# Masks, counting row and chunk operands of a graph network's VectorE work in PSUM

### What is the reference?

```python
h = node_features @ enc_W + enc_b
for l in range(3):
    cat = concatenate([h[src], h[dst], edge_features], axis=-1)
    m = relu(cat @ msg_W1[l] + msg_b1[l]) @ msg_W2[l] + msg_b2[l]
    agg = segment_sum(m, dst, num_segments=n_nodes)
    gi, gh = agg @ gru_Wih[l] + gru_bih[l], h @ gru_Whh[l] + gru_bhh[l]
    r, z = sigmoid(gi_r + gh_r), sigmoid(gi_z + gh_z)
    n = tanh(gi_n + r * gh_n)
    h = (1 - z) * n + z * h
y = x + relu(h @ ro_W1 + ro_b1) @ ro_W2 + ro_b2
out = (y - mean(y)) / sqrt(var(y) + 1e-5)
```

### Which lines change?

Once at the start, the counting row 0 to 97 is copied into PSUM, where the one-hot compare now reads it. Once in four steps the masks of the group are copied from SBUF (bf16) into PSUM (f32), where the mask instruction reads them. Tanh writes into the PSUM bank of the n gate, the difference of the GRU goes there too, and the last layer's residual sum stays in its PSUM bank. The sums of step k-1 stand before the mask of step k, and the one-hot compares of the next group stand between mask and fold. All new PSUM operands lie in banks that were in use.

```diff
+        spots_ps = sum_ps[:, 256:256 + HOT]
+        masks_ps = sum_ps[:, 384:384 + GROUP * 2 * EDGE_TILES]
...
-                    nc.scalar.activation(n_hi[HID:128, 0:w], npre[:, 0:w], ACT.Tanh, bias=bias_in[:, l:l + 1]).then_inc(n_ready, 1)
+                    nc.scalar.activation(n_ps[HID:128, 0:w], npre[:, 0:w], ACT.Tanh, bias=bias_in[:, l:l + 1]).then_inc(n_ready, 1)
...
-                nc.vector.tensor_tensor(hot_all[n % 2][:], first, iota_f[:].unsqueeze(1).to_broadcast([128, GROUP * BLOCKS, HOT]), ALU.is_equal)
+                nc.vector.tensor_tensor(hot_all[n % 2][:], first, spots_ps.unsqueeze(1).to_broadcast([128, GROUP * BLOCKS, HOT]), ALU.is_equal)
...
+
+            def drop_masked(k):
+
+                m = k % STEPS
                 dve.wait_ge(joined, k + 1)
+                if k % GROUP == 0:
+                    group_masks = masks[:, BLOCKS * m:BLOCKS * (m + GROUP)].rearrange("p b j g -> p (b j g)")
+                    nc.vector.tensor_copy(masks_ps, group_masks).then_inc(masks_in, 1)
+                    dve.wait_ge(masks_in, k // GROUP + 1)
                 runs = both.rearrange("p (f e) -> p f e", f=HID)
-                edge_masks = masks[:, BLOCKS * m:BLOCKS * (m + 1)].rearrange("p b j g -> p (b j g)").unsqueeze(1).to_broadcast([128, HID, 2 * EDGE_TILES])
+                edge_masks = masks_ps[:, k % GROUP * 2 * EDGE_TILES:(k % GROUP + 1) * 2 * EDGE_TILES].unsqueeze(1).to_broadcast([128, HID, 2 * EDGE_TILES])
                 nc.vector.scalar_tensor_tensor(runs, runs, 0.0, edge_masks, ALU.max, ALU.mult).then_inc(masked, 1)
...
-                    nc.vector.tensor_tensor(diff[:, 0:w], state[HID:128, here], n_hi[HID:128, 0:w], ALU.subtract).then_inc(gru, 1)
+                    nc.vector.tensor_tensor(n_ps[0:HID, 0:w], state[HID:128, here], n_ps[HID:128, 0:w], ALU.subtract).then_inc(gru, 1)
                     dve.wait_ge(gru, g0 + 4)
-                    nc.vector.tensor_tensor(zdiff[HID:128, 0:w], zr[0:HID, 0:w], diff[:, 0:w], ALU.mult).then_inc(gru, 1)
+                    nc.vector.tensor_tensor(zdiff[HID:128, 0:w], zr[0:HID, 0:w], n_ps[0:HID, 0:w], ALU.mult).then_inc(gru, 1)
                     dve.wait_ge(gru, g0 + 5)
-                    nc.vector.tensor_tensor(state[HID:128, here], n_hi[HID:128, 0:w], zdiff[HID:128, 0:w], ALU.add).then_inc(gru, 1)
+                    nc.vector.tensor_tensor(state[HID:128, here], n_ps[HID:128, 0:w], zdiff[HID:128, 0:w], ALU.add).then_inc(gru, 1)
...
+                    ys = pq_ps[0:p, 0:4 * HID].rearrange("p (j f) -> p j f", j=4)
+                    nc.vector.tensor_tensor(ys, ys, x_rows[0:p], ALU.add).then_inc(norm, 1)
...
+                dve.wait_ge(enc_staged, ENC_PAIRS)
+                nc.vector.tensor_copy(spots_ps, iota_i[:]).then_inc(in_psum, 1)
...
                             keep(k - 1, bases[(m - 1) % GROUP])
-                        fold(k)
-                        if m % GROUP == 0:
-                            bases = group_bases(dve, mybir.EngineType.DVE, m // GROUP)
+                        drop_masked(k)
                         if m % GROUP == 1 and k // GROUP + 1 < LAYERS * GROUPS:
                             make_hot(k // GROUP + 1)
                         if m % GROUP == 2 and k // GROUP + 1 < LAYERS * GROUPS:
                             make_hot_t(k // GROUP + 1)
+                        fold(k)
+                        if m % GROUP == 0:
+                            bases = group_bases(dve, mybir.EngineType.DVE, m // GROUP)
                         for c, j in chunk_stages(m):
                             fast_chunk(l, c, j)
```

More of the change, by code:

```diff
@@ L236, in build @@
         counted = sem("counted")
+        in_psum = sem("in_psum")
+        masks_in = sem("masks_in")
         enc_in = sem("enc_in")
@@ L1248, in fast_chunk @@
                     dve.wait_ge(xr_in, c * 16 + 16)
-                    nc.vector.tensor_tensor(y[0:p], pq_ps[0:p, 0:4 * HID].rearrange("p (j f) -> p j f", j=4), x_rows[0:p], ALU.add).then_inc(norm, 1)
+                    ys = pq_ps[0:p, 0:4 * HID].rearrange("p (j f) -> p j f", j=4)
+                    nc.vector.tensor_tensor(ys, ys, x_rows[0:p], ALU.add).then_inc(norm, 1)
                     dve.wait_ge(norm, n0 + 1)
-                    nc.vector.tensor_reduce(ysum[0:p], y[0:p], AX.X, ALU.add).then_inc(norm, 1)
+                    nc.vector.tensor_reduce(ysum[0:p], ys, AX.X, ALU.add).then_inc(norm, 1)
                     dve.wait_ge(norm, n0 + 2)
@@ L1254, in fast_chunk @@
                     dve.wait_ge(norm, n0 + 3)
-                    nc.vector.tensor_tensor(yc[0:p], y[0:p], ymean[0:p].unsqueeze(2).to_broadcast([p, 4, HID]), ALU.subtract).then_inc(norm, 1)
+                    nc.vector.tensor_tensor(yc[0:p], ys, ymean[0:p].unsqueeze(2).to_broadcast([p, 4, HID]), ALU.subtract).then_inc(norm, 1)
                     dve.wait_ge(norm, n0 + 4)
@@ L1279, in _ @@
                 dve.wait_ge(prepared, 5)
+                dve.wait_ge(in_psum, 1)
                 make_hot(0)
```

### What did one profiled run look like?

One profiled execution on the slowest core, in us unless ns is written; L12 is line 12 of the kernel. 1 busy time (PEld: TensorE's weight loads), 2 busy tenths in 40 slices (PEclk: granted clock), 3 DMA queues, 4 the chain that ended last, 5 costly groups with the idle time before them and its releaser, 6 DMA issues.

```text
span 6724.0 us, 31883 instructions
## 1 busy us (share of the span) xinstructions
PE 2906.5 (43%) x8612; PEld 1825.4 (27%) x8612; DVE 3940.9 (59%) x4549; ACT 347.2 (5%) x529; POOL 5070.2 (75%) x5016
## 2 busy tenths in 40 slices
PE   4444444444444444444444444434444444444444
PEld 3222222222222222222222222222222222222222
DVE  4666666666666555555555555555555665566556
ACT  1000000000000000000000000000000000000001
POOL 5777777777777677777777777767777777777776
PEclk6666666656666655555556555666566655655555
DMA  5222211212221121112222211212111122121211
GB/s 139 49 48 49 49 49 48 48 48 49 49 49 48 44 49 48 46 46 48 48 48 48 48 48 48 48 46 48 48 48 48 43 49 48 48 49 48 48 48 36
DMA packets 359503, 335.46 MB, mean 50 GB/s; under 512 B 97985, under 2 KB 263395, under 8 KB 358889
## 3 DMA queue, kind: packets, MB, share of 16 engines
q0 software_dynamic: 160224, 164.84, 11.1%
q1 hardware_dynamic: 181615, 149.25, 8.3%
q10 hardware_dynamic: 17474, 19.25, 1.0%
HBM read 310.11 MB, written 22.83 MB: 50 GB/s over the span
## 4 chain that ended last, share of the span: by engine, by line
POOL 74%; issue 23%; DMA 1%; PE 1%; DVE 1%; ACT 0%; SPq 0%; ACTq 0%; DVEq 0%; POOLq 0%
POOL p_src L598 74%; DMA q_tab<-p_src 1%; DVE pre L1198 0%; PE bank L765 0%; PE bank L629 0%; PE bank L766 0%; DVE folds L1210 0%; ACT p_src L828 0%; DMA p_src<-p_tab,idx_all 0%; DVE p_src L1195 0%; PE bank L752 0%; PE bank L773 0%; DMA q_tab<-stage 0%; PE bank L777 0%; DVE n_hi L1234 0%
## 5 line engine op out<-in xcount | busy, mean ns | idle before, releaser
L598 POOL DMA_INDIRECT p_src<-p_tab,idx_all x4983 | 5044.4, 1012 | 1621.4 <-issue 1517.7
L1195 DVE TENSOR_TENSOR p_src<-pre_ps,p_src 128x512 f32<-128x512 f32 x624 | 431.5, 692 | 2579.9 <-DMA p_src<-p_tab,idx_all 2571.6
L752 PE MATMUL bank<-hot,folds 128*128 128x96 f32 x2496 | 658.1, 412 | 2195.9 <-DVE folds L1210 2195.9
L752 PEld LDWEIGHTS bank<-hot,folds 128*128 128x128 f32 x2496 | 529.5, 294 | 2363.4 <-DVE folds L1210 2307.6
L735 PE MATMUL pre_ps<-w_edges,msg 128*128 128x512 f32 x1248 | 1116.8, 994 | 36.0 <-DMA windows_sb<-q_tab 35.9
L1205 DVE SCALAR_TENSOR_TENSOR pre<-pre,rel 128x1024 f32<-128x1024 f32 x624 | 775.8, 1243 | 21.3
L1210 DVE TENSOR_REDUCE folds<-pre 128x256 f32<-128x1024 f32 x624 | 753.2, 1207 | 0.1
L1198 DVE TENSOR_TENSOR pre<-p_src,hott_ps 128x1024 f32<-128x1024 f32 x312 | 585.2, 1876 | 10.6
L1198 DVE TENSOR_TENSOR pre<-p_src,bank 128x1024 f32<-128x1024 f32 x312 | 583.2, 1869 | 10.6
L749 PE MATMUL bank<-hot,counts 128*33 128x97 bf16 x832 | 98.9, 261 | 990.5 <-DVE folds L1210 990.5
L765 PE MATMUL bank<-state,gate_w 128*128 128x468 f32 x324 | 273.5, 944 | 493.0 <-ACT chunk_sum L909 344.0
(11 more groups left out here) (134 smaller groups left out, 1506.9 us busy)
## 6 DMA issues: line engine op xcount, KB each, us to landing
p_src<-p_tab,idx_all POOLq DMA_INDIRECT x4983, 2.4
pick<-rel_tab SPq DMA_DIRECT2D x156, 384.0 KB, 4.5
msg<-in_edge_k SPq DMA_DIRECT2D x156, 256.0 KB
windows_sb<-q_tab SPq DMA_DIRECT2D x624, 48.0 KB
p_tab<-stage ACTq DMA_DIRECT2D x52, 117.0 KB
q_tab<-stage ACTq DMA_DIRECT2D x52, 117.0 KB
state<-in_x_t ACTq DMA_DIRECT2D x1, 3159.0 KB, 19.3
p_tab<-p_src SPq DMA_DIRECT2D x13, 234.0 KB
```

Source lines behind the costliest of these rows:

```text
L598: pool.indirect_dma_start(out=p_src[r][0:rows, t, :], out_offset=None, in_=p_tab[l][0:NODES, :], in_offset=bass.IndirectOffsetOnAxis(ap=id ...
L752: last = nc.tensor.matmul(fold_ps, folds[:, b, :], hot_all[n % 2][:, s * BLOCKS + b, 1:WINDOW + 1], start=(b == 0), stop=(b == BLOCKS - 1))
L1195: nc.vector.tensor_tensor(rows, edge_ps[k % 2], rows, ALU.add).then_inc(with_edge, 1)
```

### How long did it take before?

| What | Value |
|---|---|
| time, median of three runs | 6687.03 us |
| the profiled execution, its time and span | 6725.76 us, 6724.0 us |
| GpSimd busy | 5070.2 us, 75% |
| VectorE busy | 3940.9 us, 59% |
| TensorE busy (matmuls) | 2906.5 us, 43% |
| chain that ended last | GpSimd 74%, issue 23% |
| L1205, the mask, x624 | 775.8 us, mean 1243 ns |
| L1169, the one-hot compare, x156 | 150.6 us, mean 965 ns |
| L1180, the compare for the transposed one-hot, x156 | 115.7 us, mean 742 ns |
| L1195, idle ahead of it, ended by a gather | 2571.6 us |

### Faster or slower?

Faster: a run takes 3.2% less time than it did.

The changed kernel takes 6470.08 us (median of eight runs, 6466.89 to 6474.26) where the kernel before takes 6682.83 us (median of eight, 6667.46 to 6701.64): a ratio of 0.9682, 95% interval 0.967 to 0.9694. The span of the profiled execution falls from 6724.0 to 6466.7 us.

A forecast was written before the change was run, and what follows sets the result against it. GpSimd's back-to-back row gathers were taken to set the time. From 6687 us, 286 us of gather lengthening came off and 45 us was allowed for what is left: about 6446 us, range 6405 to 6520 us.

The forecast's parts named there:

- GpSimd sets the time: GpSimd issues 4983 row gathers back to back, with 1517.7 us of issue gaps; VectorE only follows, waiting for rows.
- a gather starting under a two-operand SBUF instruction waits for its end: Gathers starting during VectorE's mask or one-hot compare stretch to 1.98 or 1.73 us; under the join, one PSUM operand, 0.95 us.
- the sum, 6687 - 286 + 45: Whole-kernel time of 6687 us, less 286 us of gather lengthening, plus 45 us allowed for what is left: about 6446 us.
- The 286 us: Gather lengthening on the path: GpSimd busy 5044.4 us, against 4759 us with all 4983 gathers at the 0.955 us median.
- The split: Of the gather lengthening, about 122 us to the compare's 156 runs, most of the remaining 164 us to the mask.
- The allowance of 45 us: Lengthening left after the change: the other compare of 0.74 us, the last layer's squares and products, the new mask copies.
- the order only moves work into idle time: On VectorE, the order of sums, mask and fold only moves work into its idle time; no gain or cost given.
- The fear that it is the instruction and not the place of its operands: The later mask could stop a gather in each of 624 steps, 312 us, about 6835 us; slower by over 0.3%: 0.03.

### Why was the prediction right, and where its sum was off?

The main cause of the gain, 3.2% in the first runs and 1.6% when both kernels ran once more, is that GpSimd's gathers, which run one after the other and set the time, no longer stand still while VectorE runs instructions with both operands in SBUF. In the first pair of profiled executions the gathers are busy 257.9 us less and the span is 257.3 us shorter, in the second pair 106.6 and 103.5 us. With the masks alone copied into SBUF and not PSUM the kernel took 6538.57 us, where the kernel before took 6533.25 us in that set of runs: the gain is gone, and 314 gathers are stopped again. With the new order alone and all operands in SBUF it took 6561.48 us, 0.36% more than the kernel before.

- That GpSimd sets the time was right. In eight traces the span less the gathers' busy time lies between 1677 and 1685 us, and VectorE's idle time before the edge sums only shrinks by what the gathers save (2571.6 us to 2309.3 us waiting for rows).
- That a gather starting under a two-operand SBUF instruction waits for its end, and one under an instruction with a PSUM operand does not, was right. All 126 gathers that started 0.05 to 0.15 us into the mask were stopped before, and none of 63 after. The Trainium skill says so in "SBUF — State Buffer", section "Who interferes with whom": a VectorE instruction with two SBUF inputs contends with a GpSimd instruction that reads SBUF (the gathers read their indices there), one with at most one such input does not unless it runs in a mode that takes both of VectorE's port pairs. The trace agrees, with 126 stopped against none.
- The step that failed is the sum, 6687 - 286 + 45: the time before, less what the gathers took above their median of 0.955 us, plus an allowance for what would be left of that. The 286 us were read from a profiled execution of 6725.76 us and taken from a median of other runs, 39 us lower. The net fall of 241 us is near the 257 us that the profiled span fell, but the timed medians fell by 212.8 us. How many gathers the kernel before stops depends on a few hundredths of a microsecond, and it took 6683, 6533 and 6561 us in three sets of runs, while the changed kernel took 6470 and 6454 us. The lengthening of one trace should have been taken from the span of that trace: 6724.0 - 286 + 45 is 6483 us, 16 us above the changed kernel's span of 6466.7 us. The forecast of 6446 us came within 24 us of the 6470.08 us measured partly by luck: the base was 39 us too low for the trace, the allowance 17 us too high.
- The split was off. The prediction gave the one-hot compare 122 us, as if it stopped a gather in each of its 156 runs, and the mask most of the remaining 164 us. The trace has 54.7 us (70 gathers) and 200.1 us (242 gathers). With the counting row alone back in SBUF the compare cost 56.7 us.
- The allowance of 45 us for what is left was near. Counted as it was, above 0.955 us for every gather, 27.7 us were left (4786.5 - 4759); the gathers over 1.00 us alone, above 0.952 us each, make 45.7 us. Of the three causes that it named, the last layer's squares and products and the mask copies have almost no part, and 45.2 us are the transposed compare. That one has a single tensor input, in SBUF, and runs 96x1024 elements in 742 ns, where the fold, which reads 1024 elements to a partition too, takes 1207 ns. It stops gathers although it has one such input.
- That the order only moves work into idle time was not quite right. Ahead of the fold the transposed compare lengthens more gathers than behind it: 45.2 and 29.8 us in two traces, against 15.0 and 15.2 us in two of the kernel before. That holds with the masks in PSUM: in the same order with the masks in SBUF it was 1.7 and 2.7 us. With the PSUM operands and that compare behind the fold 14.8 us were left, and the kernel took 6443.15 us (the changed kernel 6470.08 and 6453.61 us, in other sets of runs). The new order of sums and mask keeps the mask behind TensorE's writes to the PSUM bank that the masks share, because the sums wait for those writes.
- The fear that it is the instruction and not the place of its operands (about 6835 us) is ruled out: the same mask instruction stopped 242 gathers with the masks in SBUF and none with them in PSUM.
- What the PSUM operands of the chunk's operations and the norm gave is not shown by a run of its own. They and the norm lengthened gathers by 19.0 us before and 0.5 us after, but with the new order alone, their operands in SBUF, it was some 4 us.

### What carries over to other kernels?

Where GpSimd issues transfers back to back, compare the longest of them with the median, and look in the timeline at what VectorE runs where the long ones start; where that is an instruction with both operands in SBUF, a copy of the smaller operand into PSUM can be worth it, as here, even if VectorE itself gains nothing. A loss that hangs on which of two engines starts first by a few hundredths of a microsecond varies between runs of one kernel, so its size is read against the span of its own trace and checked on several. Before a PSUM bank takes a second tenant, see what orders its users.

### What was not expected of the hardware?

- The stop ends at a fixed distance: a gather stopped by the mask, the one-hot compare or the chunk's operations ends 0.77 to 0.85 us after their end, for nearly all of its 0.95 us. So what is blocked lies near the gather's start. Nor does a gather hold VectorE for its length: before, masks that began up to 0.044 us ahead of a gather or up to 0.03 us behind its start took at most 1.30 us in place of 1.23 us, and the gather 0.95 us; later masks lost nothing. The section "SBUF: two separate sides" of the Trainium skill's "SBUF — State Buffer" has the first to start keep the shared ports for the whole instruction. For the gathers the trace shows less, under 0.08 us of 0.95 us.
- The transposed compare lengthens gathers in a second way, late in them. In the trace of the changed kernel one that started 0.28 us before it ended 0.12 us after its end (114.95 + 1.14 = 116.09 us, and 115.23 + 0.74 = 115.97 us):

```profile
114.95 1.14 POOL L602 DMA_INDIRECT p_src<-p_tab,idx_all  x1 [0.30 <-issue]
115.23 0.74 DVE L1184 TENSOR_SCALAR pick<-pick,row_f 96x1024 f32<-96x1024 f32 x1
```

  No gather that had started 0.10 us or more ahead of the mask was lengthened by it. The section "Who interferes with whom" of the Trainium skill's "SBUF — State Buffer" names `tensor_scalar` among the instructions that can take both of VectorE's port pairs in a fast mode; the 0.12 us agree with the 115 ns that this page of the Trainium skill gives, in "A bandwidth-pool intuition that's wrong (but worth ruling out)", for a blocked transfer after VectorE's end.
